# Metaformer block kernel: a third PSUM bank for the scan's B, and the expert weighing moved from VectorE to GpSimd

## The chip, the cores and the metric

The kernel runs on one core of one Trainium2 chip. The metric is the device time of one execution in microseconds (us), the median of three runs. All five engines of the core take part: TensorE (PE; its weight loads are shown as PEld), VectorE (DVE), ScalarE (ACT), GpSimd (POOL), and SyncE (SP), which issues the DMAs.

## The reference

The input is 32 images of 56 x 56 positions with 64 channels. Each image passes through four residual parts:

```
x = x + conv3x3(layernorm(x)) + bias
t = x as tokens
t = t + sum over the top 2 of 8 experts:  weight * (gelu(ln(t) @ W1[e] + b1[e]) @ W2[e] + b2[e])    # hidden 128
x = x + mamba(ln(x))        # sequences along the height; 128 channels d, 16 states s
      dA[d,s,t] = exp(dt[d,t] * A[d,s]);   dBu[d,s,t] = dt[d,t] * xc[d,t] * B[s,t]
      h = dA * h + dBu  (a scan over t);   y[d,t] = sum over s of h[d,s,t] * C[s,t]
      y = (y + xc * D_skip) * silu(z);     out = rmsnorm(y @ W_out) * ln_w
t = t + the same kind of mixture of 8 experts   # hidden 64
```

All is in float32. The router weight of an expert is zero for a token that did not choose it, so every expert can be computed for every token and its hidden values be multiplied by the token's weight ("weighed") before the second matrix.

## The kernel before

**Chunks and steps.** An image is cut into eight chunks of 448 or 336 columns (a column is one position; 448, 448, 336, 336, twice). The 128 channels lie on the partitions. The scan handles one chunk and one of the 16 states at a time: this is a step, and an image has 8 x 16 = 128 steps. In this document steps are numbered 0 to 127 and chunks 0 to 7. A step has, on DVE and in this order: the product with C of the step before (`product`, L1132: `state <- pB * rows_b`), dBu (L1144: `pB <- dtx * pB`, in place in PSUM) and the scan (L1147: `pB <- dA, pB`). Ahead of that, PE spreads row s of B over all 128 partitions with one bf16 matmul into a PSUM bank (`broadcast`, L1346). ACT makes dA with an exponential (`decay`, L882). POOL adds the 16 products of a chunk up in `ysum` (`accumulate`, L689). The rows of C come from DRAM by a DMA that repeats them on every partition (`rows_in`, L557).

**B's banks.** There are two banks, pB0 and pB1, and step t uses bank t % 2. The matmul for step t+1 is issued at the end of step t's work on PE (`spread`), and waits for `g_done` of step t-1, since that product is the last reader of its bank.

**One order for all engines.** `ticks()` writes a list of jobs for each of the 128 steps ("ticks"), and every engine walks through this one list and does its own part of each job. A step has an early and a late half; `core` (the scan step) ends the early half, `spread` the late half. The list mixes three stages on three images: F (norm, convolution, first experts) of the next image, M (the scan) of this one, B (second experts) of the last one. An engine runs its instructions in this order and waits on semaphores.

**Experts.** A unit is one expert on one group of columns (448 or 336 for each of two halves `wh`). `expert_in` has two PE matmuls into pH0 and pH1 (L1284) and two gelus on ACT into one of six slots of `hid` (L808). `expert_weigh` is two multiplications of `hid` by `mask` (L1084). `mask` holds the router weights, repeated over the partitions by two DMAs (`mask_in`, L585) into one of three slots; `mask_in` waits for the count `weighed` of the unit that had the slot. `expert_out` has two PE matmuls that add to the bank pY (L1301). After the last expert of a group, `y_copy` (ACT, L819) empties pY, and `y_t` transposes it on PE (L1311) and adds it to the residual on DVE (L1093). The table `WINDOWS` gives for each stretch of eight steps from step 32 to step 119 how many units are started: 48 units an image, 96 weighings, 3072 in all.

**Other PSUM.** pL holds the router logits (L1260), pM0 and pM1 are taken in turn by all small jobs (`SHARED`), pH has two banks, pY one; with pB that is eight.

**dt.** In steps 9 to 12 of a chunk (counted from the chunk's start), POOL also makes dt and dtx of the next chunk: seven operations a chunk (L657, L670, L674), and the decays of the next chunk wait for them.

## Time and profile before

| what | value |
|---|---|
| median of 3 runs | 15186.16 us (15158.33 to 15198.77) |
| the profiled execution | 15163.1 us, its span 15161.3 us |
| busy: DVE, PE, ACT, POOL | 12533.6 (83%), 8857.1 (58%), 8160.1 (54%), 6880.2 (45%) us |
| chain that ended last | DVE 45%, PE 26%, issue 16%, ACT 5%, DMA 3% |
| mean granted TensorE clock | 0.675 |

The span is the time from the first to the last instruction. The busy times are sums over stretches with different limits: in the first chunks of an image there is no expert work, in the later ones there is. An image in the middle of the run takes some 468 us from the first scan of one image to that of the next. The chain follows the work that ended last backwards: where it names an engine, that engine was doing what the rest waited for.

### The profile page before, as it was taken

Reading aid. Unit: us, or ns where it says so; the run is one execution under the profiler, and the core shown is the slowest. Engines: PE = TensorE matmul, PEld = TensorE weight load, DVE = VectorE, ACT = ScalarE, POOL = GpSimd, SP = SyncE. Lnnn points to the kernel's source line nnn. Section 1 sums busy time; section 2 is a strip of 40 time slices with the busy share of each in tenths; the row PEclk is TensorE's granted clock in tenths of the full one; section 3 lists DMA queues with packets and bytes.
Section 4 is the critical chain, followed back from the end, with each engine's and each line's share of the span. In section 5 each row is a group of like instructions: output and inputs, shape, how many; then the busy total and the mean of one; then the engine's idle time right before and its main releaser. Section 6 shows DMA issues by size and latency. Waiting matters only on the chain.

```text
span 15161.3 us, 164660 instructions
## 1 busy us (share of the span) xinstructions
PE 8857.1 (58%) x29383; PEld 3439.3 (23%) x29383; DVE 12533.6 (83%) x19949; ACT 8160.1 (54%) x15252; POOL 6880.2 (45%) x5787
## 2 busy tenths in 40 slices
PE   4556555565555655556655556555565555655554
PEld 2222222222222222222222222222222222222221
DVE  4888888888888888888888888888888888888887
ACT  3555555555555555555555555555555555555554
POOL 2544445444444444444444444445444444444453
PEclk7666666666666666666666666666676666766666
DMA  2444444444334443344433444444444344443343
GB/s 69 104 115 104 101 100 102 119 105 103 100 98 117 107 106 100 92 115 114 103 99 96 112 114 104 101 100 102 117 106 102 98 102 115 105 106 99 96 118 89
DMA packets 993603, 1575.67 MB, mean 104 GB/s; under 512 B 320400, under 2 KB 723008, under 8 KB 992320
## 3 DMA queue, kind: packets, MB, share of 16 engines
q1 hardware_dynamic: 992320, 1562.62, 42.3%
q14 instruction: 973, 7.97, 0.2%
q8 instruction: 310, 5.08, 0.1%
HBM read 1498.01 MB, written 64.23 MB: 103 GB/s over the span
## 4 chain that ended last, share of the span: by engine, by line
DVE 45%; PE 26%; issue 16%; ACT 5%; DMA 3%; SPq 2%; DVEq 1%; POOL 1%; ACTq 0%; POOLq 0%
DVE pB L1147 14%; DVE pB L1144 9%; DVE state L1132 7%; PE pH L1284 6%; DVE hid L1084 5%; PE pY L1301 4%; PE pM L1336 3%; PE pY L1239 2%; PE pL L1260 2%; ACT hid L808 2%; PE pB L1346 2%; DMA xin<-in_x_dram 2%; PE pM L1214 2%; DVE ysum L1157 1%; PE pM L1364 1%
## 5 line engine op out<-in xcount | busy, mean ns | idle before, releaser
L689 POOL TENSOR_TENSOR ysum<-ysum,state 128x448 f32<-128x448 f32 (+1 forms) x3584 | 3683.7, 1028 | 5781.3 <-DVE state L1132 5762.8
L1147 DVE TENSOR_TENSOR_SCAN pB<-dA,pB 128x448 f32<-128x448 f32 (+1 forms) x4096 | 4010.0, 979 | 423.3 <-DVE pB L1144 0.9
L1144 DVE TENSOR_TENSOR pB<-dtx,pB 128x448 f32<-128x448 f32 (+1 forms) x4096 | 2302.0, 562 | 1334.9 <-PE pB L1346 1196.0
L1346 PE MATMUL pB<-bc,pickm 128*128 128x448 bf16 (+1 forms) x4096 | 1743.0, 431 | 2490.0 <-DVE state L1132 2459.9
L882 ACT ACTIVATE dA<-dt,A 128x440 f32<-128x440 f32 (+1 forms) x4096 | 2152.0, 604 | 847.5 <-POOL dt L670 834.5
L1132 DVE TENSOR_TENSOR state<-pB,rows_b 128x448 f32<-128x448 f32 (+1 forms) x4096 | 2289.1, 559 | 163.5 <-DMA rows_b<-rows_d 77.4
L1084 DVE TENSOR_TENSOR hid<-hid,mask 128x448 f32<-128x448 f32 (+1 forms) x3072 | 1978.8, 657 | 106.7 <-DMA mask<-weights_f_d 58.1
L1301 PE MATMUL pY<-hid,wout_f 128*64 128x448 f32 (+1 forms) x4096 | 1273.4, 713 | 779.3 <-DVE hid L1084 779.3
L808 ACT ACTIVATE hid<-pH,hbias_f 128x336 f32<-128x336 f32 (+1 forms) x2048 | 1088.4, 582 | 1132.3 <-PE pH L1284 1126.1
L1346 PEld LDWEIGHTS pB<-bc,pickm 128*128 128x128 bf16 x4096 | 429.9, 106 | 4834.0 <-DVE state L1132 3558.9
L1284 PE MATMUL pH<-dual_f,win_f 64*128 64x448 f32 (+1 forms) x4096 | 1185.9, 663 | 391.1 <-ACT hid L808 387.0
L657 POOL TENSOR_TENSOR lo<-lo,fac 128x448 f32<-128x448 f32 (+1 forms) x768 | 856.8, 1116 | 588.7 <-ACT fac L867 585.8
L1301 PE MATMUL pY<-hid,wout_b 128*64 128x336 f32 (+1 forms) x2048 | 656.1, 733 | 662.6 <-DVE hid L1084 662.4
L808 ACT ACTIVATE hid<-pH,hbias_b 128x336 f32<-128x336 f32 (+1 forms) x1024 | 545.6, 584 | 895.0 <-PE pH L1284 894.0
L689 POOL TENSOR_TENSOR ysum<-state 128x448 f32<-128x448 f32 (+1 forms) x256 | 259.2, 1013 | 1512.2 <-DVE state L1132 1512.2
L711 ACT ACT_TABLE_LOAD x719 | 922.5, 1283 | 12.7
L849 ACT ACTIVATE rest<-pM 32x448 f32<-32x448 f32 (+1 forms) x256 | 124.7, 487 | 1344.0 <-PE pM L1336 1344.0
L1239 PE MATMUL pY<-cst,cw 128*64 128x336 f32 (+1 forms) x3072 | 716.5, 594 | 218.4 <-ACT square L782 116.1
L1284 PE MATMUL pH<-dual_b,win_b 64*128 64x336 f32 (+1 forms) x2048 | 706.2, 779 | 185.8 <-ACT hid L808 185.8
L1336 PE MATMUL pM<-xc,wx 128*128 128x448 f32 (+1 forms) x512 | 409.1, 901 | 328.8 <-DVE xc L1099 328.8
L1284 PEld LDWEIGHTS pH<-dual_f,win_f 64*128 64x128 f32 x4096 | 377.1, 225 | 901.3 <-ACT hid L808 693.9
L1214 PE MATMUL pM<-ident,xh_f 112*128 112x112 f32 x1344 | 320.8, 389 | 437.7 <-POOL xh_f L633 388.0
(177 smaller groups left out, 14013.0 us busy)
## 6 DMA issues: line engine op xcount, KB each, us to landing
rows_b<-rows_d SPq DMA_DIRECT2D x1024, 448.0 KB, 4.9
rows_b<-rows_d SPq DMA_DIRECT2D x1024, 336.0 KB, 4.7
mask<-weights_f_d SPq DMA_DIRECT2D x1024, 224.0 KB, 4.6
mask<-weights_f_d SPq DMA_DIRECT2D x1024, 168.0 KB, 4.3
mask<-weights_b_d SPq DMA_DIRECT2D x512, 224.0 KB, 4.3
mask<-weights_b_d SPq DMA_DIRECT2D x512, 168.0 KB, 3.5
xin<-in_x_dram SPq DMA_DIRECT2D x128, 196.0 KB
residual_d<-x SPq DMA_DIRECT2D x32, 784.0 KB, 4.9
```

Of the source, the lines that this page charges most:

```text
L689: TT(ysum[:, k % 2, :n], before, state[:, t % NST, :n], ALU.add).then_inc(sems["acc_done"], 1)
L711: act.preload_act_table_set(tables)
L808: go(hid[:, WH * slot + wh, :n], pH[wh][:, :n], ACT.Gelu, bias=hbias[t][:, e:e + 1]).then_inc(sems["gelu_done"], 1)
L882: go(seqs(dA[:, s, :], n)[:, :, 1:H], seqs(dt[:, :], n)[:, :, 1:H], ACT.Exp, scale=A[:, s:s + 1]).then_inc(sems["decay_done"], 1)
L1084: dve.tensor_tensor(hid[:, slot, :n], hid[:, slot, :n], mask[:, m, wh, :n], ALU.mult).then_inc(sems["weighed"], 1)
L1132: dve.tensor_tensor(state[:, t % NST, :n], pB[t % 2][:, :n], rows_b[:, t // GS % CSLOTS, r:r + n], ALU.mult).then_inc(sems["g_done"], 1)
L1144: dve.tensor_tensor(h, dtx[:, k % 2, :n], h, ALU.mult).then_inc(sems["dBu_done"], 1)
L1147: dve.tensor_tensor_scan(out=h, data0=dA[:, s, :n], data1=h, initial=0.0, op0=ALU.mult, op1=ALU.add).then_inc(sems["scan_done"], 1)
L1239: i = mm(pY[wh * C:wh * C + C, :n * TILE], cw[:, kw, pair, :], cst[:, w0:w0 + JP * n, h0:h0 + H], start=(kw == 0 and pair == 0), stop=(kw ...
L1284: i = mm(pH[wh][:, :m], win[t][rs, e * 128:(e + 1) * 128], dual[t][rs, c0:c0 + m], start=True, stop=True)
L1301: i = mm(pY[wh * C:wh * C + C, :m], wout[t][:, e, :], hid[:, slot + wh, :m], start=False, stop=False, skip_group_check=True)
L1346: mm(bank[:, :m], pickm[:, s:s + 1].broadcast_to([128, 128]), bc[:, k % 2, :m], start=True, stop=True).then_inc(sems["B_ready"], 1)
```

## The change

Four things change together.

1. **Banks.** `BBANKS = 3`: B and the state have three banks, step t uses bank t % 3, and `spread` of step t issues the matmul for step t+2. It still waits for the product of step t-1.
2. **Logits.** The bank for this is pL's. The logits are now made in one piece behind the last `dual` of an image and take pM0 or pM1 in turn with the other small jobs.
3. **Weighing.** `expert_weigh` stands in POOL's program and no longer in DVE's. Its place in the list of jobs is the same.
4. **Products later.** `expert_out` comes two halves, that is one step, later (`half += 2`), and `y_copy` with it. `y_t` is put at the same half as `y_copy` or later, in the early half instead of the late one. The norm in front of the scan (tag "m") starts a step later.

```diff
-HBANKS, HSLOTS, NST = 2, 12, 4
+HBANKS, HSLOTS, NST, BBANKS = 2, 12, 4, 3
...
     for j, tick in enumerate((33, 33, 34, 34)):
         put(tick, "F", "dual", "f", j)
-        put(tick + j % 2, "F", "logits", "f", j)
+    put(34, "F", "logits", "f")
     route("f", "F", 35)
-    norm("m", "F", 99, 100, 102, 103, 109)
+    norm("m", "F", 100, 101, 103, 104, 109)
...
             free.append(half + 2)
+            half += 2
             put_half(half + 2, st, "expert_out", *pair)
             if pair[-1] == last[tag]:
                 put_half(half + 3, st, "y_copy", *pair[:2])
                 tick_ = half // 2 + 2
-                put(S * (tick_ // S) + 9 if 3 <= tick_ % S <= 8 else tick_, st, "y_t", *pair[:2])
+                put_half(2 * (S * (tick_ // S) + 9) if 4 <= tick_ % S <= 8 else 2 * tick_, st, "y_t", *pair[:2])
...
-        pB = [pb(f"pB{n}") for n in range(2)]
+        pB = [pb(f"pB{n}") for n in range(BBANKS)]
         pH = [pb(f"pH{n}") for n in range(HBANKS)]
-        pL, pY = pb("pL"), pb("pY")
+        pY = pb("pY")
...
+            def expert_weigh(body, a, t, j, e, wh):
+                n, u = GROUPS[j][1] * TILE, body.nth("unit", t, j, e)
+                slot = WH * (body.use[("unit", t, j, e)][1] % (HSLOTS // WH)) + wh
+                m = mask_slot(body, t, j, e)
+                pool.wait_ge(*upto("gelu_done", WH * u + wh + 1))
+                pool.wait_ge(*upto(f"mask_loaded{m}", 32 * (body.nth("mask", t, j, e) + 1)))
+                TT(hid[:, slot, :n], hid[:, slot, :n], mask[:, m, wh, :n], ALU.mult).then_inc(sems["weighed"], 1)
...
-                dve.tensor_tensor(hid[:, slot, :n], hid[:, slot, :n], mask[:, m, wh, :n], ALU.mult).then_inc(sems["weighed"], 1)
...
-            def logits(body, a, t, j):
+            def logits(body, a, t):
+                pe.wait_ge(*nth(f"dual_done_{t}", a, NG))
+                bank, ready = shared(body, "logits", t)
...
-                bank = pB[t % 2]
+                bank = pB[t % BBANKS]
                 m = cols(k)[-1]
                 if s == 0:
                     pe.wait_ge(*nth("bc_done", a, k + 1))
-                pe.wait_ge(*nth("g_done", a, t - 1))
+                user = t - BBANKS if t >= BBANKS else (TICKS_N - 1) // BBANKS * BBANKS + t - TICKS_N
+                user -= BBANKS if user >= 0 and t < BBANKS else 0
+                pe.wait_ge(*nth("g_done", a, user + 1))
                 mm(bank[:, :m], pickm[:, s:s + 1].broadcast_to([128, 128]), bc[:, k % 2, :m], start=True,
                    stop=True).then_inc(sems["B_ready"], 1)
...
             def spread(body, a, k, s):
                 t = S * k + s
-                if t + 1 < TICKS_N:
-                    broadcast(a, t + 1)
+                if t + BBANKS - 1 < TICKS_N:
+                    broadcast(a, t + BBANKS - 1)
```

Three places show what moves. Line numbers of the changed kernel differ by a few: its weighing is L696, its accumulation L688, its dt operations L656, L669 and L673, its B L1344, its expert matmuls L1280 and L1297, its transposes L1307 and its addition L1092. In these lists the scan is called SCALAR_TENSOR_TENSOR.

**Place 1, POOL in the last steps of chunk 3 (steps 57 to 63).** `lo`, `dt` and `dtx` belong to the dt of chunk 4. POOL before:

```order
L657 TENSOR_TENSOR lo<-lo,fac 128x448
L689 TENSOR_TENSOR ysum<-ysum,state 128x336
L657 TENSOR_TENSOR lo<-lo,fac 128x448
L689 TENSOR_TENSOR ysum<-ysum,state 128x336
L657 TENSOR_TENSOR lo<-lo,ex 128x448
L670 TENSOR_TENSOR dt<-dt,lo 128x448
L674 TENSOR_TENSOR dtx<-dt,xc 128x448
L689 TENSOR_TENSOR ysum<-ysum,state 128x336 x4
```

POOL now, in the same steps:

```order
L656 TENSOR_TENSOR lo<-lo,fac 128x448
L696 TENSOR_TENSOR hid<-hid,mask 128x448
L688 TENSOR_TENSOR ysum<-ysum,state 128x336
L656 TENSOR_TENSOR lo<-lo,fac 128x448
L696 TENSOR_TENSOR hid<-hid,mask 128x448 x2
L688 TENSOR_TENSOR ysum<-ysum,state 128x336
L656 TENSOR_TENSOR lo<-lo,ex 128x448
L669 TENSOR_TENSOR dt<-dt,lo 128x448
L673 TENSOR_TENSOR dtx<-dt,xc 128x448
L696 TENSOR_TENSOR hid<-hid,mask 128x448
L688 TENSOR_TENSOR ysum<-ysum,state 128x336
```

One or two weighings of a half stand in front of each accumulation, in the steps that also hold the dt operations.

**Place 2, PE in steps 97 to 99,** where the first experts (`wout_f`) end and the second (`win_b`) begin; `ychan` is the transposition of the last group's result. PE before:

```order
L1346 MATMUL pB1<-bc,pickm 128x336
L1301 MATMUL pY<-hid,wout_f 64x336 x2
L1284 MATMUL pH0<-dual_b,win_b 128x448
L1284 MATMUL pH1<-dual_b,win_b 128x448
L1346 MATMUL pB0<-bc,pickm 128x336
L1284 MATMUL pH0<-dual_b,win_b 128x448
L1284 MATMUL pH1<-dual_b,win_b 128x448
L1311 MATMUL pM1<-ident,ychan 112x128 x3
```

PE now, at the same steps:

```order
L1344 MATMUL pB0<-bc,pickm 128x336
L1280 MATMUL pH0<-dual_b,win_b 128x448
L1280 MATMUL pH1<-dual_b,win_b 128x448
L1297 MATMUL pY<-hid,wout_f 64x336 x2
L1344 MATMUL pB1<-bc,pickm 128x336
L1307 MATMUL pM1<-ident,ychan 112x128 x3
```

The last product of the group moved behind the next B and the next unit's first matmuls; between it and the transposition only one B is left. The banks of B go round in threes.

**Place 3, DVE at the same steps,** with the addition `x <- pM, x` that needs this transposition. DVE before:

```order
L1147 SCALAR_TENSOR_TENSOR pB<-dA,pB 128x336
L1157 SCALAR_TENSOR_TENSOR ysum<-xc,dskip,ysum 128x336
L1160 TENSOR_TENSOR ysum<-ysum,zg 128x336
L1093 TENSOR_TENSOR x<-pM,x 112x384
L1084 TENSOR_TENSOR hid<-hid,mask 128x336
L1132 TENSOR_TENSOR state<-pB,rows_b 128x336
```

DVE now, in the same steps:

```order
L1146 SCALAR_TENSOR_TENSOR pB<-dA,pB 128x336
L1156 SCALAR_TENSOR_TENSOR ysum<-xc,dskip,ysum 128x336
L1159 TENSOR_TENSOR ysum<-ysum,zg 128x336
L1092 TENSOR_TENSOR x<-pM,x 112x384
L1131 TENSOR_TENSOR state<-pB,rows_b 128x336
```

The addition stands where it stood; the weighing behind it is gone.

## Rows read from the trace of the kernel before

**Rows 1.** The page: span, and busy time of each engine.

```profile
span 15161.3 us, 164660 instructions
PE 8857.1 (58%) x29383; PEld 3439.3 (23%) x29383; DVE 12533.6 (83%) x19949; ACT 8160.1 (54%) x15252; POOL 6880.2 (45%) x5787
```

**Rows 2.** Groups by form: line, engine, operation, shape, count | busy us, mean ns | idle.

```profile
L1147 DVE TENSOR_TENSOR_SCAN pB<-dA,pB 128x448 f32<-128x448 f32 x2048 | 2244.6, 1096 | 211.7 <-ACT dA L882 0.5 <-DVE pB L1144 0.5
L689 POOL TENSOR_TENSOR ysum<-ysum,state 128x448 f32<-128x448 f32 x1792 | 2041.4, 1139 | 2898.0 <-DVE state L1132 2894.6
L689 POOL TENSOR_TENSOR ysum<-ysum,state 128x336 f32<-128x336 f32 x1792 | 1642.3, 916 | 2883.4 <-DVE state L1132 2868.2
L1144 DVE TENSOR_TENSOR pB<-dtx,pB 128x448 f32<-128x448 f32 x2048 | 1271.0, 621 | 778.5 <-PE pB L1346 641.2 <-issue 125.4 <-POOL dtx L674 8.1
L1132 DVE TENSOR_TENSOR state<-pB,rows_b 128x448 f32<-128x448 f32 x2048 | 1264.9, 618 | 49.0 <-DVE pB L1147 0.5
L1084 DVE TENSOR_TENSOR hid<-hid,mask 128x448 f32<-128x448 f32 x1536 | 1078.3, 720 | 74.8 <-DMA mask<-weights_f_d 49.5 <-DMA mask<-weights_b_d 12.3 <-ACT hid L808 7.7
L1144 DVE TENSOR_TENSOR pB<-dtx,pB 128x336 f32<-128x336 f32 x2048 | 1031.0, 503 | 556.3 <-PE pB L1346 554.9
L1084 DVE TENSOR_TENSOR hid<-hid,mask 128x336 f32<-128x336 f32 x1536 | 900.5, 594 | 31.9 <-ACT hid L808 10.3 <-DMA mask<-weights_f_d 8.6 <-DMA mask<-weights_b_d 6.3
```

**Rows 3.** One image's busy times: chunks 0-1, chunk 2, chunks 3-6, chunk 7.

```profile
2982.60:3120.70 138.10, 65.03 (x239) 31.08 (x241) 112.01 (x159) 57.09 (x109) 75.24 (x51) 0.62 0.21 64
3120.70:3187.40 66.70, 45.58 (x150) 19.14 (x148) 48.51 (x91) 33.98 (x66) 19.63 (x22) 0.63 0.44 108
3187.40:3400.20 212.80, 139.66 (x446) 46.24 (x444) 190.29 (x300) 134.83 (x246) 95.82 (x87) 0.71 0.55 128
3400.20:3451.50 51.30, 27.37 (x89) 11.72 (x87) 41.23 (x75) 29.57 (x57) 24.46 (x23) 0.63 0.51 120
```

Columns there: stretch and its length in us, busy us of PE, PEld, DVE, ACT and POOL with the number of instructions, granted clock, DMA share, GB/s.

**Rows 4.** The same stretches, the weighings (L1084) on DVE alone.

```profile
3120.70:3187.40 66.70, 10.10 (x16) 0.63 0.44 108
3187.40:3400.20 212.80, 47.46 (x71) 0.71 0.55 128
3400.20:3451.50 51.30, 4.49 (x9) 0.63 0.51 120
```

**Rows 5.** Waits of DVE in those four stretches: us in total, times, longest.

```profile
DVE pB L1144 <- PE pB L1346: 13.3, 6, 7.7
...
DVE pB L1144 <- PE pB L1346: 9.1, 3, 4.7
...
DVE pB L1144 <- PE pB L1346: 14.5, 11, 3.7
DVE x L1093 <- PE pM L1311: 0.4, 1, 0.4
...
DVE pB L1144 <- PE pB L1346: 1.2, 2, 0.9
```

**Rows 6.** Timeline of DVE in chunk 0, step 9: start, length, instruction.

```profile
3021.73 0.62 DVE L1132 TENSOR_TENSOR state<-pB,rows_b 128x448 f32<-128x448 f32 x1
3030.04 0.63 DVE L1144 TENSOR_TENSOR pB<-dtx,pB 128x448 f32<-128x448 f32 x1 [7.68 <-PE pB L1346]
```

**Rows 7.** Last quarter of chunk 3: all engines, then L1084 alone.

```profile
3225.20:3236.20 11.00, 6.22 (x18) 1.50 (x16) 10.59 (x18) 7.27 (x12) 10.61 (x11) 0.63 0.78 164
...
3225.20:3236.20 11.00, 4.08 (x5) 0.63 0.78 164
```

**Rows 8.** Timeline: a POOL operation beside two weighings on DVE.

```profile
5149.02 2.11 POOL L657 TENSOR_TENSOR lo<-lo,fac 128x448 f32<-128x448 f32 x1
5149.22 0.92 DVE L1084 TENSOR_TENSOR hid<-hid,mask 128x336 f32<-128x336 f32 x2
```

**Rows 9.** Groups by form: the transposition and the copy ahead of `y_t`.

```profile
L1311 PE MATMUL pM<-ident,ychan 128*112 128x128 f32 x896 | 164.4, 304 | 4.8 <-ACT ychan L819 4.8
L819 ACT ACTIVATE ychan<-pY 128x448 f32<-128x448 f32 x128 | 68.7, 537 | 17.3 <-PE pY L1301 16.3
```

50 lines of the change are left out of this document (19 added, 31 removed).

## The prediction

> **What bounds the kernel now.** I read the page first: DVE is busy for 12534 of 15161 us, 83%, POOL for 45% [rows 1]. DVE is the engine to look at, and POOL has room on average. Averages hide the stages, so I read one image in four stretches [rows 3], 468.9 us in all: in chunks 0-1 (138.1 us) there is no weighing, in chunks 3-6 (212.8 us) it is densest. In the latter DVE is busy for 190.3 us, 89%; in the former for only 81%. Then the groups by form [rows 2]: a step of 448 columns costs DVE 1.096 (scan) + 0.621 (dBu) + 0.618 (product) = 2.34 us, and the weighings take 1078.3 + 900.5 = 1979 us of DVE, all in the line that the scan waits in. Last the waits [rows 5]: in this image DVE waits 13.3 + 9.1 + 14.5 + 1.2 = 38.1 us for B, 22 times; over the whole run it is 641 + 555 = 1196 us [rows 2]. These two items, 3175 us, are what the change aims at.
>
> **The weighing.** DVE loses 10.10 + 47.46 + 4.49 = 62.05 us an image [rows 4]; 1979/62.05 is 31.9 images, and by the waits for B 1196/38.1 is 31.4, so I scale an image by 31.5. POOL gains 96 operations of two SBUF inputs. Its accumulation is the same form: 1.139 us for 448 columns, 0.916 for 336 [rows 2], mean 1.03, 99 us an image, 3156 us in all. A weighing costs POOL 1.6 times what it cost DVE, but on an engine with 55% idle time.
>
> The page "GPSIMD Engine Reference" of the Trainium skill, section "4.1 Engine selection", gives elementwise work of two inputs to VectorE, GpSimd being about twice as slow. The rows here agree in direction, 1.139 against 0.720 us. If the whole difference, 3156 - 1979, stood on the path, the time would be 16340 us; that case is counted with the slower rival below.
>
> Does POOL hold it? In chunks 3-6 it has 95.8 us of work and gets 71 x 1.03 = 73: 168.8 us [rows 3, 4]. DVE keeps 212.8 - 47.5 - 14.5 (waits for B) = 150.8 [rows 3 to 5]. So in these chunks POOL becomes the engine that sets the pace, and the floor is 168.8. But its load is uneven: in the last quarter of chunk 3 it is already busy for 10.6 of 11.0 us with the dt of the next chunk, and five weighings join: 10.6 + 5 x 1.139 = 16.3 us, longer than the quarter takes now [rows 7]. If nothing of such a burst is carried into other steps, four of them cost 4 x 16.3 = 65.2 us, and the other 168.8 us lose their 47.5 - 4 x 4.1 = 31.1 of weighing and 14.5 of waits: 123.2, together 188.4. What carries a burst is short: DVE may run four products ahead of POOL (the ring `state`), but SP refills a mask only after POOL's weighing, and the rows of C are queued behind that refill on SP; and `post_gate` on DVE waits for the chunk's last accumulation. I therefore take the upper end, 188: what is carried pays for the waits in order below.
>
> **What the new wait holds up.** POOL now waits for the gelu and the mask in front of an accumulation. Queued behind it are the accumulation (DVE's product waits for it, four steps later), dt and dtx (ACT's decays). On DVE the same waits cost 75 + 32 us in the whole run [rows 2], so they seldom end last; I cost them at nothing, and 107 us bounds them as long as gelus are as early as now.
>
> **Three banks.** A matmul for B may now end one step later without stopping DVE. So each wait for B loses up to a step, 2.34 us. In chunks 0-1 one wait is 7.68 us [rows 6]: PE stands before a transposition and B queues behind it. It falls to 5.3; the other five (5.6 us) go: 138.1 - 2.3 - 5.6 = 130.2. In chunk 2 three waits of 9.1 us lose some 6 (a step of 336 columns is shorter). In chunks 3-6 all 14.5 us in 11 waits (longest 3.7) are within the no-carry sum. Bounds: nothing gained (38.1 us an image stay, where PE's backlog simply grows by the step it is given) and all gained.
>
> **Chunk 2 and chunk 7.** Chunk 2: 66.7 - 10.1 - 6 = 50.6. The list packs the first ten weighings of the first experts in its last steps, nearly two a step: 0.92 + 2 x 1.14 = 3.2 us of POOL, where DVE would need about 2 (2.34 x 336/448, and the fixed part more). Five such steps cost up to 6 us; I take 4, as POOL is idle in the rest of this chunk: 54.6. Chunk 7: 51.3 - 4.5 - 1.2, and 1 us for POOL's dt: 46.6.
>
> **Products a step later.** PE waits less for `hid`, which helps B behind it. The price is at the end of a group: the last product now stands directly ahead of copy and transposition, while DVE's addition stays where it was in DVE's order, ahead of the next product. From the product's end it is 0.537 (copy) + 4 x 0.304 = 1.75 us at least [rows 9], and now nothing lies between but one B. DVE waited for this 0.4 us in chunks 3-6 [rows 5]. Five of eight groups an image have no room any more: between 0 and 5 x 1.75 = 9 us; it is inside my 188 and 54.6 by some 5.
>
> **At nothing.** The logits are the same matmuls in one bunch, hidden under DVE's steps by the second bank ahead; if not, PE waits with pM for the router's first operation on DVE, at most a step, 2 us, for each of two routers. The norm that starts a step later keeps its last part at step 109.
>
> **Sum.** 130.2 + 54.6 + 188 + 46.6 = 419.4 us an image against 468.9 (138.1 + 66.7 + 212.8 + 51.3): 49.5 less, x 31.5 = 1559. From the profiled execution's 15163 us that gives 13600 us; it is 0.15% under the median of the runs shown, so the number stands for both. Other engines in chunks 3-6: PE 139.7 and ACT 134.8 of 188 us, 74% and 72%, near but not ahead.
>
> **Rivals.**
> - *Bursts are carried, DVE stays the bound.* For it: POOL's mean load is under DVE's in all stretches but one. Against it: the short leash of masks and `post_gate`. Then chunks 3-6 take 168.8 and all waits for B go: 124.8 + 50.6 + 168.8 + 45.6 = 389.8, 79 x 31.5 = 2490 us less, 12670. I let this case reach up to 13150.
> - *The waits for B stay, and lag adds up.* PE works in order too; if it lags by a step all the time, the third bank is used up and DVE waits as now, and every `y_t` waits. 138.1 + 60.6 + (188.4 + 14.5) + 48 = 449.6, 19 x 31.5 = 610 less: 14550. For it: PE is busy 45.6 of the 54.6 us I give chunk 2. Against it: most waits are short.
> - *Slower: weighings on POOL run at the rate of contended ones.* Beside DVE's weighings a POOL operation of 448 columns took 2.11 us, twice its usual [rows 8]. If POOL's weighings took 2.1 us each, POOL would need 95.8 + 71 x 2.1 = 245 us in chunks 3-6, and the accumulations, DVE's products behind them, and the scan would follow: 130.2 + 66.7 + 245 + 51.3 = 493, 24 x 31.5 = 760 more, 15900. It decides against the change from about 1.7 us a weighing on (95.8 + 71 x 1.7 = 216.5). Against it: the long rows stand beside weighings on DVE, which go. The Trainium skill, "GPSIMD Engine Reference", "1. Specifications", says that the two engines contend when DVE has two SBUF inputs; rows 8 agree (2.11 us), and by it this rival fails, as the three DVE operations of a step have one input in PSUM.
>
> **How the numbers follow.** Forecast (13150 to 14050): 0.62. Bursts carried (below 13150): 0.09. Waits stay (14050 to 15110): 0.22. No change: 0.02. Slower: 0.05. A difference under about 0.3% can't be told from none here. Faster is 0.62 + 0.09 + 0.22 = 0.93. A range of 12950 to 14450 holds the forecast, half of the second case and two thirds of the third: 0.8.
>
> **What would show it.** Right: DVE's busy time falls by about 1980 us to some 10550, POOL's rises to about 10000, with weighings of 1.14 and 0.92 us; waits of L1143 (dBu) for B fall to 300 to 500 us; DVE waits for POOL's accumulations and for SP's rows, which it hardly does now; chunks 3-6 take 180 to 195 us. Wrong: weighings well over 1.2 us (slower), waits for B near 1200 us (third case), chunks 3-6 near 170 us (second). New waits of DVE for transpositions above 5 us an image would show the price of the later products as mis-sized.

## The result and the profile after

The changed kernel takes 14582.47 us (median of 4 runs, 14577.65 to 14604.41) against 15175.83 us of the kernel before on the same chip: the ratio is 0.9611, with a 95% interval of 0.9593 to 0.9629. It is faster by about 590 us. The prediction was 1559 us less, 13600 us, with a range up to 14450: the direction was right, the size was not, and the time lies outside the range. 982 us are to be explained. The profiled execution took 14578.06 us.

The page of the kernel after: its span and the busy times, as in [rows 1].

```profile
span 14576.1 us, 164632 instructions
...
PE 8576.6 (59%) x29383; PEld 3324.5 (23%) x29383; DVE 11267.6 (77%) x16877; ACT 8148.3 (56%) x15252; POOL 9716.7 (67%) x8859
```

DVE's busy time falls by 1266 us (12533.6 to 11267.6), not by the 1979 that the weighings took there. In the trace of before, the weighings' records overlap those of DVE's other operations: only 1606 us of its busy time are theirs alone. And its other operations last 340 us longer now, 217 of them the first operation of `post_gate`. Its idle time grows too. POOL's rises by 2836 us. No engine is over 77%. The groups by form, as in [rows 2] (line numbers of the kernel after: weighing L696, now on POOL; accumulation L688; dBu L1143; L1156 is the first operation of `post_gate`):

```profile
L688 POOL TENSOR_TENSOR ysum<-ysum,state 128x448 f32<-128x448 f32 x1792 | 2037.5, 1137 | 1870.0 <-DVE state L1131 1869.2
...
L696 POOL TENSOR_TENSOR hid<-hid,mask 128x448 f32<-128x448 f32 x1536 | 1733.3, 1140 | 67.9 <-DMA mask<-weights_f_d 33.4 <-DMA mask<-weights_b_d 25.5 <-ACT hid L815 8.8
...
L696 POOL TENSOR_TENSOR hid<-hid,mask 128x336 f32<-128x336 f32 x1536 | 1391.5, 911 | 18.8 <-ACT hid L815 11.8 <-DMA mask<-weights_f_d 6.3 <-DMA mask<-weights_b_d 0.4
...
L1143 DVE TENSOR_TENSOR pB<-dtx,pB 128x448 f32<-128x448 f32 x2048 | 1269.7, 620 | 357.7 <-PE pB L1344 208.3 <-issue 122.7 <-POOL dtx L673 25.5
...
L1143 DVE TENSOR_TENSOR pB<-dtx,pB 128x336 f32<-128x336 f32 x2048 | 1030.8, 503 | 272.0 <-PE pB L1344 269.8
...
L1156 DVE SCALAR_TENSOR_TENSOR ysum<-xc,dskip,ysum 128x336 f32<-128x336 f32 x128 | 314.9, 2460 | 1.0 <-POOL ysum L688 1.0
```

A weighing on POOL lasts 1.140 and 0.911 us, as was assumed. Waits for B fell from 1196 us to 208.3 + 269.8 = 478 us. But the addition of `y_t`, which waited 59.5 us before, now waits 811 us, all for one line of PE, the transposition; and the product waits 241.8 us for rows, 77 before. The first operation of `post_gate` goes from 1158 to 2460 ns in its form of 336 columns. Before, then after:

```profile
L1132 DVE TENSOR_TENSOR state<-pB,rows_b 128x448 f32<-128x448 f32 (+1 forms) x4096 | 2289.1, 559 | 163.5 <-DMA rows_b<-rows_d 77.4 <-DVE pB L1147 6.0 <-POOL ysum L689 0.9
...
L1157 DVE SCALAR_TENSOR_TENSOR ysum<-xc,dskip,ysum 128x336 f32<-128x336 f32 x128 | 148.2, 1158 | 1.0 <-POOL ysum L689 1.0
...
L1093 DVE TENSOR_TENSOR x<-pM,x 112x512 f32<-112x512 f32 (+1 forms) x256 | 158.3, 618 | 61.6 <-PE pM L1311 59.5
```

```profile
L1131 DVE TENSOR_TENSOR state<-pB,rows_b 128x448 f32<-128x448 f32 (+1 forms) x4096 | 2309.1, 564 | 473.0 <-DMA rows_b<-rows_d 241.8
...
L1092 DVE TENSOR_TENSOR x<-pM,x 112x512 f32<-112x512 f32 (+1 forms) x256 | 159.7, 624 | 811.1 <-PE pM L1307 811.0
```

One image in four stretches, as in [rows 3] (chunks 0-1, chunk 2, chunks 3-6, chunk 7; busy us of PE, PEld, DVE, ACT and POOL, granted clock, DMA share, GB/s). This image takes 450.2 us, the one of before 468.9:

```profile
8280.20:8411.40 131.20, 60.47 (x239) 27.11 (x241) 114.10 (x158) 56.61 (x109) 75.43 (x51) 0.66 0.21 66
8411.40:8472.30 60.90, 43.02 (x137) 18.07 (x135) 41.03 (x75) 34.52 (x66) 29.47 (x31) 0.61 0.38 96
8472.30:8680.20 207.90, 136.92 (x453) 46.37 (x453) 159.57 (x229) 134.70 (x246) 160.93 (x159) 0.75 0.59 137
8680.20:8730.40 50.20, 26.91 (x93) 10.80 (x91) 39.31 (x65) 29.46 (x58) 37.79 (x38) 0.67 0.50 125
```

Chunks 0-1 are where they were forecast, 131.2 us against 130.2. Chunks 3-6 take 207.9 us against 188, though POOL is busy for 160.9 us there (the forecast's floor was 168.8) and DVE for 159.6. Neither fills the stretch. TensorE's granted clock rose there, from 0.71 [rows 3] to 0.75, so a slower TensorE is not behind the miss. DVE's waits in chunks 3-6, as in [rows 5] (us in total, times, longest):

```profile
DVE x L1092 <- PE pM L1307: 15.4, 5, 5.0
DVE pB L1143 <- PE pB L1344: 14.3, 10, 3.2
DVE state L1131 <- DMA rows_b<-rows_d: 5.4, 5, 3.2
```

The waits for B are 14.3 us here, as much as before the third bank (14.5). In chunks 0-1, where no weighing is, one of 1.2 us is left of 13.3, and the 7.68 us of step 9 [rows 6] are now a wait of 5.4 us at step 10, for the transposition that `cst` is copied from.

**What stands behind the addition.** The timeline in step 56, in chunk 3 of this image (start, length, instruction, idle before it):

```profile
8498.87 0.97 PE L1297 MATMUL pY<-hid,wout_f 128*64 128x448 f32 x4
...
8499.39 1.28 ACT L718 ACT_TABLE_LOAD   x1
...
8500.68 1.16 ACT L815 ACTIVATE hid<-pH,hbias_f 128x448 f32<-128x448 f32 x2
...
8501.73 0.66 ACT L872 ACTIVATE lo<-ex,fbias 128x448 f32<-128x448 f32 x1
...
8502.91 0.53 ACT L826 ACTIVATE ychan<-pY 128x448 f32<-128x448 f32 x1
...
8503.49 0.65 PE L1307 MATMUL pM<-ident,ychan 128*112 128x128 f32 x4 [3.40 <-ACT ychan L826]
...
8504.17 0.69 DVE L1092 TENSOR_TENSOR x<-pM,x 112x512 f32<-112x512 f32 x1 [4.96 <-PE pM L1307]
...
8505.44 0.89 POOL L688 TENSOR_TENSOR ysum<-ysum,state 128x336 f32<-128x336 f32 x1 [6.13 <-DVE state L1131]
```

The group's last product ends on PE at 8499.84. ACT empties the bank at 8502.91 only: a table load, two gelus and two operations of dt stand ahead of it in its order. The transposition and DVE's addition follow, and DVE has waited 4.96 us, POOL 6.13. The shortest way (1.75 us from the product's end) was the forecast's price; ACT's queue was not in it.

**What stands behind a burst on POOL.** The timeline at the change from chunk 3 to chunk 4, POOL's, PE's and DVE's rows in part:

```profile
8524.35 1.13 POOL L673 TENSOR_TENSOR dtx<-dt,xc 128x448 f32<-128x448 f32 x1
...
8525.44 1.13 POOL L696 TENSOR_TENSOR hid<-hid,mask 128x448 f32<-128x448 f32 x1
...
8526.54 0.90 POOL L688 TENSOR_TENSOR ysum<-ysum,state 128x336 f32<-128x336 f32 x1
8527.39 1.13 POOL L696 TENSOR_TENSOR hid<-hid,mask 128x448 f32<-128x448 f32 x1
...
8528.58 1.76 PE L1297 MATMUL pY<-hid,wout_f 128*64 128x448 f32 x4 [5.44 <-POOL hid L696]
...
8530.27 0.55 PE L1344 MATMUL pB<-bc,pickm 128*128 128x448 bf16 x1
...
8530.86 0.63 DVE L1143 TENSOR_TENSOR pB<-dtx,pB 128x448 f32<-128x448 f32 x1 [2.38 <-PE pB L1344]
```

POOL works without a gap on dtx, weighings and accumulations. PE stands 5.44 us at an expert's product for the second weighing, and B, which is behind that product in PE's order, comes at 8530.27. DVE waits 2.38 us for it, in spite of two steps of lead.

### The profile page after: what moved, and what is told of

Its sections match the earlier page's. It is cut to its first block, busy times and chain, and to the rows that moved or that the text cites. A ratio compares the mean times of both kernels' runs of the same rounds, so it can differ in the third digit from the quotient of the medians.

```text
span 14576.1 us, 164632 instructions
## 1 busy us (share of the span) xinstructions
PE 8576.6 (59%) x29383; PEld 3324.5 (23%) x29383; DVE 11267.6 (77%) x16877; ACT 8148.3 (56%) x15252; POOL 9716.7 (67%) x8859
## 4 chain that ended last, share of the span: by engine, by line
DVE 29%; issue 22%; PE 20%; POOL 10%; ACT 10%; DMA 4%; SPq 2%; DVEq 1%; POOLq 1%; ACTq 0%
DVE pB L1146 8%; PE pH L1280 6%; DVE pB L1143 6%; POOL hid L696 4%; DVE state L1131 4%; PE pY L1297 3%; POOL ysum L688 3%; PE pM L1332 3%; ACT dA L889 2%; ACT hid L815 2%; DMA rows_b<-rows_d 2%; DMA xin<-in_x_dram 2%; POOL lo L656 1%; DVE ysum L1156 1%; PE pB L1344 1%
## 5 line engine op out<-in xcount | busy, mean ns | idle before, releaser
L688 POOL TENSOR_TENSOR ysum<-ysum,state 128x448 f32<-128x448 f32 (+1 forms) x3584 | 3651.3, 1019 | 3310.2 <-DVE state L1131 3301.2
L696 POOL TENSOR_TENSOR hid<-hid,mask 128x448 f32<-128x448 f32 (+1 forms) x3072 | 3123.4, 1025 | 86.7 <-DMA mask<-weights_f_d 39.7
L1344 PE MATMUL pB<-bc,pickm 128*128 128x448 bf16 (+1 forms) x4096 | 1674.7, 421 | 2273.4 <-DVE state L1131 2253.1
L1143 DVE TENSOR_TENSOR pB<-dtx,pB 128x448 f32<-128x448 f32 (+1 forms) x4096 | 2300.6, 562 | 629.7 <-PE pB L1344 478.1
L1131 DVE TENSOR_TENSOR state<-pB,rows_b 128x448 f32<-128x448 f32 (+1 forms) x4096 | 2309.1, 564 | 473.0 <-DMA rows_b<-rows_d 241.8
L1297 PE MATMUL pY<-hid,wout_f 128*64 128x448 f32 (+1 forms) x4096 | 1189.0, 669 | 867.7 <-POOL hid L696 866.5
L1344 PEld LDWEIGHTS pB<-bc,pickm 128*128 128x128 bf16 x4096 | 428.8, 107 | 4619.5 <-DVE state L1131 3434.3
L1280 PE MATMUL pH<-dual_f,win_f 64*128 64x448 f32 (+1 forms) x4096 | 1245.8, 693 | 392.1 <-ACT hid L815 385.4
L656 POOL TENSOR_TENSOR lo<-lo,fac 128x448 f32<-128x448 f32 (+1 forms) x768 | 786.1, 1024 | 729.0 <-ACT fac L874 728.5
L1280 PE MATMUL pH<-dual_b,win_b 64*128 64x336 f32 (+1 forms) x2048 | 722.1, 796 | 214.3 <-ACT hid L815 214.2
L1092 DVE TENSOR_TENSOR x<-pM,x 112x512 f32<-112x512 f32 (+1 forms) x256 | 159.7, 624 | 811.1 <-PE pM L1307 811.0
L1297 PE MATMUL pY<-hid,wout_b 128*64 128x336 f32 (+1 forms) x2048 | 612.8, 688 | 113.6 <-POOL hid L696 113.6
L688 POOL TENSOR_TENSOR ysum<-state 128x448 f32<-128x448 f32 (+1 forms) x256 | 261.1, 1020 | 515.1 <-DVE state L1131 515.1
L1280 PEld LDWEIGHTS pH<-dual_f,win_f 64*128 64x128 f32 x4096 | 388.1, 232 | 947.7 <-ACT hid L815 711.6
```

Source lines behind the costliest of these rows:

```text
L656: TT(lo[:, :n], lo[:, :n], by[:, :n], ALU.mult).then_inc(sems["dt_product"], 1)
L688: TT(ysum[:, k % 2, :n], before, state[:, t % NST, :n], ALU.add).then_inc(sems["acc_done"], 1)
L696: TT(hid[:, slot, :n], hid[:, slot, :n], mask[:, m, wh, :n], ALU.mult).then_inc(sems["weighed"], 1)
L1131: dve.tensor_tensor(state[:, t % NST, :n], pB[t % BBANKS][:, :n], rows_b[:, t // GS % CSLOTS, r:r + n], ALU.mult).then_inc(sems["g_done"], 1)
L1143: dve.tensor_tensor(h, dtx[:, k % 2, :n], h, ALU.mult).then_inc(sems["dBu_done"], 1)
L1280: i = mm(pH[wh][:, :m], win[t][rs, e * 128:(e + 1) * 128], dual[t][rs, c0:c0 + m], start=True, stop=True)
```

## Experiments

All experiments ran beside the kernel before, whose median was 15145 to 15183 us; ratios are to it. "Theory" and "rival" are the two outcomes that each expectation names. The edits are shown in part, against the changed kernel. Line numbers shift by one or more from kernel to kernel.

**Parts alone.** Four kernels take the change apart. The logits are in one piece, as in the change, in all of them.

Banks alone, weighing and products as before (the edit in words):

```
 HBANKS, HSLOTS, NST, BBANKS = 2, 12, 4, 3
-    expert_weigh in POOL's program, half += 2, y_t half a step later
+    expert_weigh in DVE's program, products, copies and additions as before
```

> The kernel before with the three banks for B alone (logits through the shared banks, as in the change); weighing on VectorE, products and additions where they were before. Theory (the banks' part is what the waits for B lose, 1196 us before and 478 us after): waits for B fall to 400 to 600 us and the time to about 14450 us. Rival (before, the wait for B covers other late work of the same step, a transposition or ScalarE's copies, which VectorE meets an instruction later): waits for B fall, others rise, and the time is 14850 us or more.

Measured: 14539.14 us, ratio 0.9590 (0.9574 to 0.9606). The theory holds in its direction and misses by 90 us: banks alone give 626 us (from 15165.28), as much as the whole change. Its dBu, both forms together:

```profile
L1142 DVE TENSOR_TENSOR pB<-dtx,pB 128x448 f32<-128x448 f32 (+1 forms) x4096 | 2292.9, 560 | 182.1 <-issue 124.2
```

Waits for B are 48.7 us, 1196 before, far below the 400 to 600 expected, and only about half of what went shows in the time. Part of the rest stands elsewhere, as in the rival, though its time did not come: additions wait 227 us (59.5 before), and the copy `cst` 170 (10.3).

Weighing on POOL alone (two banks; products and additions as before):

```
-HBANKS, HSLOTS, NST, BBANKS = 2, 12, 4, 3
+HBANKS, HSLOTS, NST, BBANKS = 2, 12, 4, 2
-            half += 2
```

> The kernel before with the weighing on GpSimd alone: two banks in use for B, products and additions where they were before. Theory (weighing was mostly filler of waits in VectorE's queue while B has one step of lead, so removing 62 us an image of it from VectorE turns much of it into waits for B and for the scan's result): waits for B rise above 1700 us, the time is 14750 to 15200 us. Rival (VectorE's busy time is the bound, so the weighing's part stands by itself): the time falls by 1000 us or more, to under 14200 us.

Measured: 15285.73 us, ratio 1.0077 (1.0061 to 1.0094): slower than the kernel before by 120 us, and above the range of the theory, whose mechanism it bears out. DVE's busy time falls to 11045 us, and its waits for B rise from 1196 to 2645 us.

Banks and weighing, without the later products:

```
-            half += 2
-                put_half(... 2 * tick_, st, "y_t", *pair[:2])
+                put(... tick_, st, "y_t", *pair[:2])
```

> The changed kernel with products, copies and additions at the places that they had before (half a step behind the second weighing in place of a step and a half), so banks and weighing on GpSimd without the later products. Theory (the later products are what was mis-priced: they move the copy a step later while the addition moves half a step): L1092's wait falls to under 5 us an image; TensorE waits for GpSimd's weighings instead, which the second bank ahead covers; time about 13950 us. Rival (products that wait for GpSimd hold up TensorE's B and first products, so that the later place is worth what it costs): waits for B rise to 900 us or more, time 14500 us or more.

Measured: 14631.38 us, 0.9646 (0.9630 to 0.9662). The rival was right: it is 92 us slower than banks alone. Its dBu, and PE's product of an expert:

```profile
L1142 DVE TENSOR_TENSOR pB<-dtx,pB 128x448 f32<-128x448 f32 (+1 forms) x4096 | 2301.7, 562 | 1285.5 <-PE pB L1343 1150.2
...
L1296 PE MATMUL pY<-hid,wout_f 128*64 128x448 f32 (+1 forms) x4096 | 1312.2, 733 | 1219.6 <-POOL hid L695 1219.3
```

The waits for B that the bank had removed (48.7 us left) are back at 1150.2 us, and PE stands 1219.3 us at this line for POOL's weighings. DVE's busy time is 11041.3 us against 12613.5 with banks alone. So the 1572 us, 50 an image, that DVE lost became waits, most of them by way of PE's order.

Banks and later products, weighing on DVE (the edit in words):

```
-            pool program: expert_weigh
+            dve program: expert_weigh
```

> The changed kernel with the weighing back on VectorE: three banks and the later products and additions. Against the three banks alone (14539 us) it tells what the later products cost or give without GpSimd's weighing. Theory (the additions that stand behind ScalarE's queue are a price of the later products wherever the weighing is done): waits at L1092's line rise from 6 to 20 us an image or more and the time to 14800 us or more. Rival (the later products also take waits from TensorE, so the sum is about nothing): 14450 to 14650 us.

Measured: 14739.84 us, 0.9727 (0.9711 to 0.9743). Between the two expectations, at 201 us over banks alone: additions wait 559 us (227 with banks alone). With DVE's weighing the later products cost 201 us; with POOL's they give 49 (14631.38 to 14582.47). Along the rows of three banks in the table below, POOL's weighing costs 92 us with products as before and gives 157 with products later.

| weighing on | products as before | products later |
|---|---|---|
| DVE, two banks | 15175.83 | not run |
| DVE, three banks | 14539.14 | 14739.84 |
| POOL, two banks | 15285.73 | not run |
| POOL, three banks | 14631.38 | 14582.47 |

**The additions.** Six of the eight additions of an image, with their transpositions, a whole step later. The other two can't move by so little: PE's `pre_in` of the same step takes both banks pM, which come free three steps on.

```
+                later = {('b', 0): 2, ('f', 0): 2, ('f', 1): 2, ('f', 2): 2, ('b', 1): 2, ('b', 3): 2}.get(tuple(pair[:2]), 0)
-                put_half(2 * (S * (tick_ // S) + 9) if ... else 2 * tick_, st, "y_t", *pair[:2])
+                put_half(later + (2 * (S * (tick_ // S) + 9) if ... else 2 * tick_), st, "y_t", *pair[:2])
```

> The changed kernel with six of the eight transpositions and additions of an expert group (y_t) one whole step later; products and copies stay. Theory (the later products are paid in VectorE's additions, which stand behind ScalarE's queue: 26 us an image of waits L1092<-PE pM, of which 17.5 us in the six places moved): the wait falls under 5 us an image for these six, and the time by 17.5 x 31.5 = about 550 us, to 14030 us. Rival (the backlog is that of ScalarE and TensorE as a whole, and the wait only reappears at product, scan or cst): the wait at L1092 falls as well, but the others grow by as much and the time stays within 14500 to 14600 us.

Measured: 14398.05 us, 0.9494 (0.9478 to 0.9510), 184 us under the changed kernel. It lies between the two. The additions' wait fell from 811 to 555 us, less than expected, while rows rose from 242 to 302 us and the wait for the next image's load from 56 to 145 us. A wait of 26 us an image is not a price of 26 us an image.

**POOL's time.** The changed kernel with a seventh of the weighing's columns; the others stay unweighed:

```
-                TT(hid[:, slot, :n], hid[:, slot, :n], mask[:, m, wh, :n], ALU.mult)
+                TT(hid[:, slot, :n // 7], hid[:, slot, :n // 7], mask[:, m, wh, :n // 7], ALU.mult)
```

> The changed kernel, in which each weighing on GpSimd multiplies only a seventh of its columns (the others stay unweighed), every wait as it was. New theory, after the first four runs (weighing on GpSimd gives VectorE 62 us an image and takes as much back: GpSimd falls behind where the step lengths' products, the accumulations and the weighings meet at the end of a chunk, TensorE stands at the experts' products, B is late, and VectorE's operations at these steps are slower beside a busy GpSimd): without most of GpSimd's work the time falls to 13400 to 14000 us. Rival (the time is lost in the order of the work, the additions behind ScalarE's queue, rows, logits, and not in GpSimd's pace): 14250 us or more.

Measured: 13952.00 us, 0.9205 (0.9190 to 0.9220), 630 us less, as the theory said. The same with six additions later:

> The changed kernel with six additions one step later, in which each weighing on GpSimd multiplies only a seventh of its columns, every wait as it was. The two causes found so far, GpSimd's pace (14582 to 13952 us with thin weighings) and the additions (14582 to 14398 us), are taken away together. Theory (they add): 13770 us, within 60. Rival (they are one: the additions wait since all that is ahead of them lags behind GpSimd, or the thin kernel's time is set by something else): 13880 us or more.

Measured: 13655.23 us, 0.8994 (0.8979 to 0.9009). It is below both expected numbers. The two causes are distinct, and with POOL's out of the way the additions are worth 297 us and not 184; so they more than add. Together they take 927 us off the changed kernel. That this ends near the 13600 of the forecast is chance: the forecast had charged some 37 us an image for POOL's bursts, and here most of the weighing is left out.

Chunks 3-6 of one image, columns as in [rows 3]: with six additions later and the weighing in full, then with thin weighings as well and DVE's waits there:

```profile
8381.30:8582.70 201.40, 134.19 (x451) 45.23 (x453) 158.19 (x230) 133.49 (x246) 159.53 (x159) 0.75 0.60 140
```

```profile
7935.70:8121.10 185.40, 125.55 (x454) 43.87 (x453) 150.63 (x230) 134.37 (x247) 108.41 (x156) 0.82 0.63 153
...
DVE x L1093 <- PE pM L1308: 11.2, 4, 4.3
DVE state L1132 <- DMA rows_b<-rows_d: 7.3, 5, 3.1
DVE pB L1144 <- PE pB L1345: 3.7, 3, 2.9
```

With six sevenths of the weighing gone, POOL is busy for 108.4 us of this stretch, and it still takes 185.4. The forecast's line of DVE there was 150.8. TensorE's granted clock is 0.82 here and 0.75 with full weighing, so the 16 us between the two are not POOL's pace alone.

**Pace, or VectorE slowed beside it?** A product on POOL that nobody waits for, at each weighing's place, in the kernel with banks alone:

```
+            def beside(body, a, t, j, e, wh):
+                pool.wait_ge(*upto("beside", WH * u + wh))
+                TT(spare[:, :n], win["f"][:, :n], win["f"][:, 512:512 + n], ALU.mult).then_inc(sems["beside"], 1)
```

> The three banks alone (14539 us; weighing on VectorE), with a product of the same shape on GpSimd at the place of each weighing, on constants and into a tile that nobody reads and nobody waits for. It tells what GpSimd's mere business costs VectorE, by operations that run longer beside it and by accumulations that come later, with no expert waiting for it. Theory (VectorE's operations are slower beside a busy GpSimd: in the changed kernel the gate's first operation went from 660 to 1052 ns and from 1158 to 2460 ns, 217 us in all): 14750 to 14950 us. Rival (only what waits for GpSimd pays): 14500 to 14600 us.

Measured: 15520.92 us, 1.0233 (1.0216 to 1.0250): 982 us more than without it, far over what the theory said. DVE's weighing by form, with banks alone:

```profile
L1082 DVE TENSOR_TENSOR hid<-hid,mask 128x448 f32<-128x448 f32 x1536 | 1096.6, 732 | 75.9 <-DMA mask<-weights_f_d 43.7 <-ACT hid L806 13.8 <-DMA mask<-weights_b_d 12.9
...
L1082 DVE TENSOR_TENSOR hid<-hid,mask 128x336 f32<-128x336 f32 x1536 | 928.1, 612 | 32.9 <-DMA mask<-weights_f_d 10.2 <-ACT hid L806 9.5 <-DMA mask<-weights_b_d 6.3
```

and with the product on POOL, with the dBu and the product of a step:

```profile
L1089 DVE TENSOR_TENSOR hid<-hid,mask 128x448 f32<-128x448 f32 x1536 | 1555.7, 1030 | 54.6 <-ACT hid L813 20.2 <-DMA mask<-weights_f_d 18.2 <-DMA mask<-weights_b_d 10.9
...
L1089 DVE TENSOR_TENSOR hid<-hid,mask 128x336 f32<-128x336 f32 x1536 | 1396.9, 917 | 32.6 <-ACT hid L813 14.2 <-DMA mask<-weights_b_d 6.3 <-DMA mask<-weights_f_d 5.3
L1149 DVE TENSOR_TENSOR pB<-dtx,pB 128x448 f32<-128x448 f32 x2048 | 1264.8, 618 | 205.4 <-issue 122.9 <-PE pB L1350 55.5 <-POOL dtx L673 26.9
L1137 DVE TENSOR_TENSOR state<-pB,rows_b 128x448 f32<-128x448 f32 x2048 | 1263.9, 617 | 48.7 <-DVE pB L1152 0.5
```

The weighing goes from 732 to 1030 ns and from 612 to 917, 928 us in all; dBu and product, with one input in PSUM, keep their 618 and 617 ns. The Trainium skill, "SBUF — State Buffer", "Who interferes with whom", states that a DVE instruction with two inputs in SBUF contends with a GpSimd instruction that reads SBUF, and that one with at most one SBUF input, outside the two-port modes, does not. This trace agrees with both halves. In the changed kernel DVE's weighings are gone, but `post_gate` has two inputs in SBUF. One of them, in step 50 of the same image (chunk 2's gate):

```profile
8479.38 3.32 POOL L696 TENSOR_TENSOR hid<-hid,mask 128x448 f32<-128x448 f32 x3
...
8480.52 4.49 DVE L1156 SCALAR_TENSOR_TENSOR ysum<-xc,dskip,ysum 128x336 f32<-128x336 f32 x1
...
8482.64 0.90 POOL L688 TENSOR_TENSOR ysum<-state 128x336 f32<-128x336 f32 x1
...
8483.49 1.15 POOL L696 TENSOR_TENSOR hid<-hid,mask 128x448 f32<-128x448 f32 x1
```

It takes 4.49 us while POOL works without a gap, and ends, at 8485.01, only after POOL's fifth operation in a row has ended at 8484.64. It does not always take a gap. The next chunk's gate got in between two operations of POOL that follow each other without one, and the second of these took 1.40 us in place of 1.13:

```profile
8536.49 1.13 POOL L688 TENSOR_TENSOR ysum<-state 128x448 f32<-128x448 f32 x1
...
8536.75 1.22 DVE L1156 SCALAR_TENSOR_TENSOR ysum<-xc,dskip,ysum 128x336 f32<-128x336 f32 x1
...
8537.57 1.40 POOL L696 TENSOR_TENSOR hid<-hid,mask 128x448 f32<-128x448 f32 x1
```

Over the run the form of 336 columns goes from 1158 ns with banks alone to 2460. The 1158 was itself a mixture: in the trace of before it is 544 ns at three of its four places and 3080 at the fourth, beside POOL's operation of 3.19 us (L627). So that trace already held DVE's side of the contention.

One partition in place of 128, first in the weighing (with six additions later; the other 127 stay unweighed), then in the product beside:

```
-                TT(hid[:, slot, :n], hid[:, slot, :n], mask[:, m, wh, :n], ALU.mult)
+                TT(hid[0:1, slot, :n], hid[0:1, slot, :n], mask[0:1, m, wh, :n], ALU.mult)
```

> The changed kernel with six additions one step later (14398 us; 13655 us with a seventh of the weighing's columns), in which each weighing multiplies all its columns but in one of the 128 partitions only, every wait as it was. If a weighing still lasts about 1 us, GpSimd's pace stays while its traffic goes. Theory A (pace: what waits for GpSimd's queue): 14300 to 14400 us. Theory B (VectorE's operations beside GpSimd's traffic, 296 us of busy time in the trace, and nothing else): 14050 to 14130 us, with the gate's first operation back at 660 and 1160 ns. Rival (it is GpSimd's time and not its bytes that slows VectorE): the gate's operation stays at 1050 ns or more.

Measured: 14371.88 us, 0.9482 (0.9465 to 0.9499): not told apart from 14398 by the intervals. A weighing of one partition lasts 1139 ns (448 columns), one of 128 lasts 1145; the gate's operation is at 955 and 1680 ns (1095 and 2348 with all partitions): less, but far from its own time. The time is in the range of theory A, pace; the rival's sign, 1050 ns or more, shows in one form of the two.

> Three banks alone, weighing on VectorE, with a product on GpSimd at each weighing's place that nobody waits for, in one of the 128 partitions in place of all (15521 us with all, 14539 us without). Theory (VectorE's operations with two inputs in SBUF slow beside GpSimd by the time that GpSimd's instruction runs, however few its partitions): 15300 to 15550 us, the weighing on VectorE at about 900 ns. Rival (they slow by GpSimd's bytes): 14540 to 14700 us, the weighing at about 600 ns.

Measured: 15605.28 us, 1.0290 (1.0272 to 1.0307), DVE's weighing at 1020 and 949 ns. DVE pays for the time that POOL's instruction runs, not for its bytes (the time lies 55 us above the expected range).

Writes of a constant in POOL's time, in place of the weighing, which is left out (six additions later), and in place of the product beside:

```
-                TT(hid[:, slot, :n], hid[:, slot, :n], mask[:, m, wh, :n], ALU.mult).then_inc(sems["weighed"], 1)
+                TT(spare[0:1, 0:1], mask[0:1, m, wh, 0:1], mask[0:1, m, wh, 1:2], ALU.mult)
+                pool.memset(spare[:, 1:560 if n == WIDE else 440], 0.5).then_inc(sems["beside"], 1)
+                pool.memset(hid[:, slot, :n], 0.5).then_inc(sems["weighed"], 1)
```

> The changed kernel with six additions one step later (14398 us), in which each weighing on GpSimd is replaced by a one-element product and two writes of a constant (one into a spare tile, one over the hidden tile's columns) of together about 1.1 us, so the weighing isn't done; every wait as it was. GpSimd is as busy and as late, but hardly reads SBUF in that time. Theory (both count): the gate's first operation returns to about 660 and 1160 ns, VectorE's busy time falls by about 296 us, and the time lies between, at 14000 to 14200 us. If pace alone counts: 14330 to 14420 us. If contention alone counts: 13650 to 13800 us. Rival (it is GpSimd's time, reads or not, that slows VectorE): the gate's operation stays over 1500 ns in its slower form.

Measured: 14290.81 us, 0.9432 (0.9416 to 0.9447). POOL is as busy as with weighings (9709 against 9717 us) and DVE's busy time falls by 237 us, most of the 296 that thin weighings take off; the gate's slower form is at 1373 ns. The time falls by 107 us only. This puts contention at some 107 us; as the product's waits for rows rise from 302 to 466 us here, for a reason that no run shows, it may be more. From here to the thin kernel with the same additions, 13655 us, it is 636 us, most of it POOL's pace: DVE's busy time differs by 59 us only. (The one-element product and the two writes take 1.23 us in the place of a weighing of 1.15, so the pace is not quite the same.) The expected range was missed; the time lies 39 us below what pace alone was to give.

> Three banks alone, weighing on VectorE, with two writes of a constant on GpSimd (each behind a one-element product) at each weighing's place, about 1.2 us, that nobody waits for (15521 us with a product of two tiles there, 14539 us with nothing). Theory (VectorE's operations with two inputs in SBUF stand only beside GpSimd's reads): the weighing on VectorE back at 612 and 732 ns, 14540 to 14640 us. Rival (beside any work of GpSimd's): weighing at 900 ns or more, 15200 us or more.

Measured: 14939.23 us, 0.9862 (0.9846 to 0.9879), the weighing at 793 and 719 ns. Neither number was met. DVE's weighing loses 258 us here against 927 beside reads, so most of the standing goes with reads; but POOL is busier (11054 us in place of 10208), its accumulations come later, the gate waits for them, and the one-element products still read.

**Where POOL's lag reaches DVE.** Products of six groups a step later again:

```
-            half += 2
+            half += 2 if tuple(pair[:2]) in (("f", 3), ("b", 2)) else 4
```

> The changed kernel with six additions one step later (14398 us), and the experts' products, copies and additions of six of the eight groups another whole step later. Theory (GpSimd's lag reaches VectorE through TensorE, which stands at the products and gives B late: 35 us an image of waits for weighings on TensorE, 13.7 us for B on VectorE): with a step more, TensorE's wait halves, B's falls under 7 us an image, and the time to 14100 to 14250 us. Rival (the lag is GpSimd's pace and the slower VectorE operations beside it, not the place of the products; or the additions stand again): 14350 us or more.

Measured: 14404.39 us, 0.9488 (0.9472 to 0.9504). The rival: waits for B fall from 421 to 221 us, and additions (555 to 656) and rows (302 to 353) take up most of it. TensorE's wait for weighings halves (940 to 463 us), as the theory said, and the time stays: more slack at PE does not help.

Rows asked for a step earlier:

```
-        tick = GS * (g - 1)
+        tick = max(GS * (g - 1) - 1, 0) if g else -GS
```

> The changed kernel with six additions one step later (14398 us), and every load of C's rows asked for one step earlier. Theory (the rows stand behind the experts' masks in SyncE's order, which follow GpSimd's weighing, and VectorE's product waits 9.6 us an image for them): the wait falls under 3 us an image and the time by 100 to 300 us, to 14100 to 14300 us. Rival (the product waits beside other late work, so the wait moves to B or to the additions): 14350 us or more.

Measured: 14336.97 us, 0.9435 (0.9419 to 0.9452). Waits for rows fall from 302 to 119 us, those for B rise from 421 to 511: 61 us stay, about a third of the 184 that the rows lost. It lies between the two expectations.

**A mixture.** Sixteen of 48 units weighed on DVE, where POOL is behind (with additions later), then the same with the earlier rows:

```
+ON_DVE = {('f', 0): (0, 1, 2, 3, 4), ('f', 1): (3, 4, 6), ('f', 2): (4, 5, 7), ('f', 3): (4,), ('b', 1): (0, 3), ('b', 2): (3,), ('b', 3): (0,)}
-                put_half(half + 1, st, "expert_weigh", *pair, wh)
+                put_half(half + 1, st, f"expert_weigh{weigher(*pair)}", *pair, wh)
```

> The changed kernel with six additions one step later (14398 us) and with the weighing of 16 of the 48 experts' units back on VectorE, with a counter for each engine: those of the first steps of the forward experts, of the last steps of a chunk, and of the steps in which the gate of the chunk before is applied. Theory (GpSimd falls behind at these places only, while elsewhere its weighing takes 0.2 to 0.5 us off each step): 13950 to 14250 us, under both kernels. Rival (VectorE gets as much back as GpSimd is relieved of): 14350 us or more.

Measured: 14309.24 us, 0.9435 (0.9419 to 0.9451), between the two expectations: 89 us are gained, less than hoped, and DVE's weighings beside POOL's are slower (866 ns, 672 with banks alone).

> The version with the weighing of 16 of 48 units on VectorE and six additions one step later (14309 us), and the rows asked for one step earlier. Theory (its wait for rows goes too): 14150 to 14270 us. Rival (with fewer weighings on GpSimd the masks, and with them the rows, are no longer late): 14280 to 14340 us.

Measured: 14285.40 us, 0.9414 (0.9398 to 0.9430), within the rival's range: 24 us, which the intervals don't tell from nothing. It is the fastest kernel that does all the work, 2.0% under the changed one.

**What the weighing on POOL is worth.** Banks, additions later, weighing on DVE:

> Three banks alone with the weighing on VectorE (14539 us) and six of the eight additions one step later, at nothing else. With 14398 us for the same on GpSimd it tells what the weighing on GpSimd is worth. Theory (the additions wait 6.4 us an image there, 3.5 of it in the six places): 14430 to 14540 us, so that GpSimd's weighing is worth about 0.5% or less. Rival (the additions' wait only moves): 14540 us or more.

Measured: 14630.61 us, 0.9649 (0.9632 to 0.9666): 91 us more than banks alone; the rival. Additions still wait, and the wait for the next image's load rises from 59 to 159 us. This kernel has its products at the old place; the one with later products and additions and POOL's weighing (14398.05) is 232 us under it. So POOL's weighing pays only together with the later products and additions; with everything in its old place it costs 92.

That load stands behind the store on SP, and the store behind the last addition. In the fastest kernel, this addition was put back:

```
-                later = {('b', 0): 2, ('f', 0): 2, ('f', 1): 2, ('f', 2): 2, ('b', 1): 2, ('b', 3): 2}.get(...)
+                later = {('b', 0): 2, ('f', 0): 2, ('f', 1): 2, ('f', 2): 2, ('b', 1): 2}.get(...)
```

> The fastest version so far that does all the work (14285 us: 16 of 48 units weighed on VectorE, rows asked for one step earlier, six additions a step later), with the last addition of an image back at its place, so that five are later. Theory (the last addition releases the store, behind which the next image's load stands in SyncE's order; its move costs 3.0 us an image of waits for xin): that wait falls from 4.9 to under 2 us an image and the time by 3.0 x 31.5 = 95 us, to about 14190 us. Rival (the wait returns at the addition itself, 1.1 us an image, or the load isn't on the path): 14240 us or more.

Measured: 14381.80 us, 0.9492 (0.9462 to 0.9523), 96 us slower, not 95 faster. The wait for the load falls from 146 to 16 us, but 167 us stand at the same instruction with nothing that the profile names. Why an image starts late there stays open.

## Why the prediction was wrong

- **Three banks: right in chunks 0-1, over-sized as a whole.** 130.2 us forecast, 131.2 measured. With banks alone all waits for B but 48.7 us go, 1147 us, and 626 us of time with them; part of the rest is waited for elsewhere, as the 5.4 us at step 10 that stood for 7.68 us at step 9 [rows 6]. The forecast took 7.9 + 6 + 14.5 + 1.2 = 29.6 us an image for this part; banks alone gave 626/31.5 = 19.9.
- **The weighing leaves DVE: the step that failed.** The forecast put DVE's line in chunks 3-6 at 150.8 us, the old length without the weighings' 47.5 and the 14.5 of waits for B, and added some 37 for POOL's bursts: 188. It measured 207.9. POOL's durations (1.140 and 0.911 us) and its work (160.9 us, floor 168.8) were right. DVE's line was not: with thin weighings and six additions later, POOL is busy for only 108.4 us there, and the stretch takes 185.4, 34.6 more than 150.8. Of these, 11.2 + 7.3 + 3.7 = 22.2 us are waits for additions, rows and B, which the 150.8 held at nothing. Another 9.8 are a reading: the weighings' 47.46 us [rows 4] overlap their neighbours' records, and only 37.7 us of DVE's busy time in that stretch, 50.1 of the image and not 62.05, are theirs alone.
- **POOL's bursts: charged too much.** With the weighing in full the stretch takes 201.4 us, 16 more than with thin weighings, where the forecast had 37 (a seventh of the weighing is left in the thin kernel, so the full price may be somewhat higher); the additions, put back, make it 207.9. How a burst acts is shown: it holds PE at a product, and PE holds B. With banks and POOL's weighing the waits for B are 1150 us, of which banks alone leave 49, and the time is 92 us longer. That late refills of the masks hold the rows is not shown: waits for rows stay at 229 us with thin weighings. That the ring `state` and the short leash are a limit was said, but paid with the no-carry sum.
- **Later products: wait mis-sized, price nearly right, for another reason.** Forecast was 0 to 9 us an image, some 5, as the shortest way of 1.75 us. DVE waited 811 us, some 26 an image and five times that estimate; in the timeline shown, because the copy stands behind gelus and dt in ACT's order. Moving six of the eight gave 184 us, 5.8 an image; 297 with thin weighings. That the price came out near 5 is luck: a wait of this size was not foreseen, and moving six of the eight took only 256 of the 811 us away. Chunk 2 (60.9 us, 54.6 forecast) has one such wait of 5.7 us, chunks 3-6 have five, 15.4 us together.
- **At nothing: DVE's operations beside POOL.** The forecast looked at dBu, scan and product, rightly (618 and 617 ns beside a busy POOL), and let the gate out, which has two inputs in SBUF: 2460 ns where banks alone have 1158. By experiment this is some 107 us. The contention itself stood in [rows 8], on POOL's side.
- **The logits at nothing:** "at most a step, 2 us" was 5.0 us of wait at step 35, but steps 33 to 35 together went from 19.6 to 13.3 us (means over the 30 images between the first and the last, from the scans' starts in both traces).
- **Chunk 7:** 50.2 against 46.6, with 1.2 us of the addition, and 2.4 us of waits for the transpositions that copy into `mst`.

By stretches the miss is 1.0 us in chunks 0-1 (131.2 - 130.2), 6.3 in chunk 2, 19.9 in chunks 3-6 and 3.6 in chunk 7: 30.8 an image, and times 31.5 that is 970 of the 982 us. The experiments' prices, 184 us for the additions, some 107 for contention and some 636 for POOL's pace, are what the changed kernel would give back. They are not shares of the miss, since the forecast had charged for POOL's pace itself.

Of the signs that the forecast named, three came: waits for B 478 us (300 to 500 expected), weighings at 1.14 and 0.91 us, and waits for rows. Three did not: DVE's busy time fell to 11268 us and not to 10550, chunks 3-6 took over 195 us, and the product hardly waits for POOL's accumulations (5.5 us). Waits for transpositions were far over the 5 us an image that were to show the later products as mis-sized. The second rival, lag that adds up and waiting `y_t`, had 14550 us and 0.22, and comes within 33 us, in part by luck: most `y_t` do wait (seven times in this image), but the waits for B that it kept at 38.1 us an image fell to some 15, and chunks 0-1 gained the 7 us that it left out. The slower rival did not happen, nor did its mechanism: weighings lasted 1.14 and 0.91 us, not 2.1. Weighing alone on POOL did cost 120 us (15165.28 to 15285.73), but with weighings of 1.13 and 0.90 us and by waits for B (1196 to 2645 us).

## What to carry to other kernels

Work that an engine does while it would wait anyway is not worth its busy time: moved to another engine, it turned into waits (50 us an image off DVE's busy time, nothing off the time). And the busy time of one group counts time in which its neighbours' records run as well: 1979 us of weighings were 1606 us of DVE's busy time. Before an operation is moved, walk the orders of all engines behind it: an engine that works in order passes a burst on to everything queued behind it, even with a spare buffer. And test the parts alone: here the bank was the gain, and the other two parts were worth nothing until the addition was moved as well.

## What the runs showed of the hardware

- DVE's operations with two inputs in SBUF stand beside POOL's reading ones, dBu and product with one input in PSUM don't: 612 to 917 ns and 732 to 1030 ns against 618 and 617 ns unchanged. They can be passed over by several operations of POOL that follow without a gap: 4.49 us for an operation of 0.54 us (544 ns is its mean in that step in the trace of before), with five ends of POOL operations inside. They can also get in between two: 1.22 us, where POOL's next operation then took 1.40 us in place of 1.13.
- POOL's time does not follow the number of partitions (1139 ns for 1 and 1145 for 128), nor does the standing of DVE's weighing (1020 and 949 ns beside one partition, 1030 and 917 beside 128).
- A write of a constant on POOL slows DVE less than a product: DVE's weighing at 793 and 719 ns (732 and 612 with no work beside it), with one-element products among the writes.
